# Two transformer layers in float32: the second layer's opening woven into its attention stage

### What does this kernel compute?

```python
# layer 0: causal attention, 16 heads of 64, low-rank keys and values; feed-forward with blockwise FP4
x  = x + L0_attn(xn) + L0_ffn(xn)
xn = layernorm(x)
# layer 1, attention: 16 heads of 8, 1024 x 1024 scores for each of 4 sequences, no mask
q, k, v = (xn @ w.T + b for w, b in ((wq, bq), (wk, bk), (wv, bv)))
attn = softmax(q @ k.T / sqrt(8) + rel_bias[bucket(k_pos - q_pos)])
a = (attn @ v) @ wo.T + bo
# layer 1, feed-forward, 128 -> 512 -> 128
ternary = lambda w: w + (clip(round(w / s), -1, 1) - w)      # s = mean(|w|)
f = gelu(xn @ ternary(W1).T + b1) @ ternary(W2).T + b2
x = x + a + f
```

### What was edited?

Stage C disappears. Its weights and its bias tables are prepared in stage A: the ternary weights, the split of the bias tables and the rows of ones by Pool, the sums of absolute values by ScalarE, the transposes as four kinds of extra group in A's order. Stage D now starts with the normalising (ordered by sequence: A is mean and subtraction, B the sum of squares, C the scaling), the projections as sixteen tasks of the score ring, then 32 cycles in each of which TensorE does one up product, none to two score tasks of the first quad's maxima, and a quarter of a down product. The low parts of q and k, and the biases added to x, are computed by Pool. The saves of q and k have two sets of buffers; the band of bias tables is fetched at the head of D's queue, ahead of the saves.

```diff
 # stage A
-                groups = []
+                groups = [("bias", 0, 0), ("bias", 1, 0), ("w4", 0, 0)]
                 for b in range(B):
                     groups += [("xn", b, 0), ("xn", b, 1), ("lat", b, 0), ("lat", b, 1), ("xq", b, 0), ("xq", b, 1)]
-                groups += [("gate", 0, 0), ("up", 0, 0), ("down", 0, 0)]
+                    if b == 0:
+                        groups += [("abs", 0, 0)]
+                groups += [("w1", 0, 0), ("w2", 0, 0), ("gate", 0, 0), ("up", 0, 0), ("down", 0, 0)]
...
+                    nc.gpsimd.memset(rows[:, :], 0.0).then_inc(rows_step, 1)
...
+                    nc.gpsimd.tensor_scalar(wq_all[:, :], wq_all[:, :], HS ** -0.5, None, ALU.mult).then_inc(wq_scaled, 1)
...
+                    for i, w in enumerate((W1_raw, W2_raw)):
+                        inv = tinv[:, i:i + 1]
...
+                        nc.gpsimd.tensor_scalar(ta[:, :], w[:, :], inv, 0.5, ALU.mult, ALU.is_gt).then_inc(t_step, 1)
+                        nc.gpsimd.tensor_scalar(tb[:, :], w[:, :], inv, -0.5, ALU.mult, ALU.is_lt).then_inc(t_step, 1)
...
+                        nc.gpsimd.tensor_tensor(tc_[:, :], ta[:, :], tb[:, :], ALU.subtract).then_inc(t_step, 1)
...
 # stage D, queue of SyncE
-                    load_rows(sp, qs[0], 0, 0, (q_hi, q_hi, q_lo, q_lo))
+                    fixed_rows(sp, 0)
...
+                                for diag, x0, x1 in ((1, x_from(f), P), (0, P, x_from(f) + BAND_W)):
+                                    sp.dma_start(band[own, f, :, :, x0 - x_from(f):x1 - x_from(f)].rearrange("r h k x -> r (h k) x"),
...
+                    def save(b):
+                        for m, (hi, lo) in enumerate(((q_hi, q_lo), (k_hi, k_lo))):
+                            sp.wait_ge(lo_done, 2 * b + m + 1)
+                            sp.dma_start(hi[b], qk_out[b % 2][m][0][:, :].bitcast(F32)).then_inc(qk_saved[b % 2][m], 16)
+                            sp.dma_start(lo[b], qk_out[b % 2][m][1][:, :].bitcast(F32)).then_inc(qk_saved[b % 2][m], 16)
+
+                    save(0)
+                    fixed_rows(sp, 1)
+                    for m in range(2):
+                        sp.wait_ge(qk_saved[0][m], 32)
+                    load(0, 0)
+                    save(1)
+                    load(0, 1)
+                    save(2)
+                    save(3)
...
 # stage D, Pool
+                    for b in range(B):
+                        for m in range(2):
+                            pool.wait_ge(qk_evac[m], 2 * b + 2)
+                            nc.gpsimd.tensor_tensor(qk_out[b % 2][m][1][:, :], qk_f[m][:, :], qk_out[b % 2][m][0][:, :].bitcast(F32), ALU.subtract)\
+                                .then_inc(lo_done, 1)
...
 # stage D, TensorE
-                    for u in range(MU):
-                        m_score(0, u - 2 * MU - XT, 0, 0, u)
-                    nm_transpose(0)
+                    for kind, b in CT:
+                        if kind == "T":
+                            turned(b)
+                        elif kind == "V":
+                            values(b)
+                        else:
+                            queries_or_keys(kind, b)
+                    for f in range(FC):
+                        up(0, f)
+                    for k in range(CYCLES):
+                        t, j = k // FC, k % FC
+                        if t + 1 < FT:
+                            up(t + 1, j)
+                        if k == M_IN_CYCLE.index(1):
+                            pe.wait_ge(band_in, 256)
+                        for u in m_in_cycle(k):
+                            m_score(0, u - 2 * MU - XT, 0, 0, u)
+                        if k == NM_CYCLE:
+                            nm_transpose(0)
+                        down(t, j)
...
 # stage D, ScalarE
+                        nc.scalar.activation(qk_f[m][:, :], slot[pos % RING][:, :], ACT.Identity, bias=bqk[:, m:m + 1], scale=scale).then_inc(qk_evac[m], 1)
+                        nc.scalar.activation(qk_out[b % 2][m][0][:, :], slot[pos % RING][:, :], ACT.Identity, bias=bqk[:, m:m + 1], scale=scale)\
...
 # stage D, VectorE
+                    for name in ("A0", "A1", "B0", "C0", "B1", "A2", "C1", "B2"):
+                        ln(name)
+                    add_bias_v(0)
...
+                    for k in range(CYCLES):
+                        if k and k % FC == 0:
+                            add_down(k // FC - 1)
+                        for u in m_in_cycle(k):
+                            m_max(0, u - 2 * MU - XT, u)
```

More of the change, by code:

```diff
@@ L60, in two_layers @@
         eps_col = sb("eps_col", [P, 1])
+        HEADS = rel_bias.shape[1]
+        HD1 = C // HEADS
+        QUADS = HEADS // 4
+        HALF = P // 2
+        PAIR_MM = 48
+        SHIFT = PAIR_MM
+        NZ = B * QUADS
+        F = W1.shape[0]
+        FC = F // P
+        SPAN = 3 * P
+        PARTS = 3
+        BAND_W = HALF + 112
+        x_from = lambda f: HALF * (1 - f)
+        m_from = lambda f: 16 + HALF * (1 - f)
+        q_hi, q_lo, k_hi, k_lo = (nc.dram_tensor(n, (B, C, T), F32).ap() for n in ("q_hi", "q_lo", "k_hi", "k_lo"))
+        step_rows = nc.dram_tensor("step_rows", (HEADS, 16, T), F32).ap()
+        x_vals = nc.dram_tensor("x_vals", (2, 2, HEADS // 2, PARTS, SPAN), BF16)
+        m_vals = nc.dram_tensor("m_vals", (2, 2, HEADS // 2, SPAN), BF16)
+        w4T = sb("w4T", [C, 4, P])
+        W1T = sb("W1T", [C, F])
+        W2T = sb("W2T", [P, FC, C])
+        rows = sb("rows", [P, 2 * T])
+        flipb = sb("flipb", [P, 2, P], BF16)
         L0 = ExitStack()
@@ L159, in _ @@
                                                 base=0, pattern=[[HS, 2], [-1, P]], channel_multiplier=1).then_inc(fold_set, 1)
+                    pool.wait_ge(fold_set, 6)
+                    nc.gpsimd.memset(ones[:, :], 1.0).then_inc(flip_step, 1)
+                    nc.gpsimd.memset(flip[:, :, :], 0.0).then_inc(flip_step, 1)
+                    pool.wait_ge(flip_step, 2)
+                    for a in range(2):
+                        half = flip[a * HALF:(a + 1) * HALF, :, :]
+                        nc.gpsimd.affine_select(out=half, in_=half, compare_op=ALU.not_equal, fill=1.0,
+                                                base=-(P - 1), pattern=[[HALF, 2], [1, P]], channel_multiplier=1).then_inc(flip_step, 1)
@@ new lines, in _ @@
+                    pool.wait_ge(flip_step, 4)
+                    nc.gpsimd.tensor_copy(flipb[:, :, :], flip[:, :, :])
+                    nc.gpsimd.memset(rows[:, :], 0.0).then_inc(rows_step, 1)
+                    qrow = rows[:, 0:T].rearrange("p (i t) -> p i t", t=P)
+                    for n, o in enumerate((32, 40, HALF + 32, HALF + 40)):
+                        pool.wait_ge(rows_step, n + 1)
+                        nc.gpsimd.affine_select(out=qrow, in_=qrow, compare_op=ALU.not_equal, fill=1.0, base=-o,
+                                                pattern=[[-1, TPB], [0, P]], channel_multiplier=1).then_inc(rows_step, 1)
@@ new lines, in _ @@
+                    for a in range(2):
+                        pool.wait_ge(rows_step, 5 + a)
+                        nc.gpsimd.affine_select(out=rows[:, T:2 * T], in_=rows[:, T:2 * T], compare_op=ALU.not_equal, fill=1.0, base=-(a * HALF + SHIFT),
+                                                pattern=[[0, T]], channel_multiplier=1).then_inc(rows_step, 1)
+                    pool.wait_ge(w_in, 64)
+                    nc.gpsimd.tensor_scalar(wq_all[:, :], wq_all[:, :], HS ** -0.5, None, ALU.mult).then_inc(wq_scaled, 1)
@@ new lines, in _ @@
+                    pool.wait_ge(rows_step, 7)
+                    pool.wait_ge(wq_scaled, 1)
+                    pool.wait_ge(grp_free, group_at["bias", 1, 0] + 1)
+                    for diag, at in ((0, SPAN - 2), (1, 0)):
+                        nc.gpsimd.tensor_scalar(offs[:, diag, :, :], vals[:, :, :], vals[:, 0, at:at + 1], None, ALU.subtract).then_inc(off_step, 1)
+                    pool.wait_ge(off_step, 2)
+                    nc.gpsimd.tensor_copy(m_part[:, :, :], offs[:, :, 1, :]).then_inc(off_step, 1)
@@ L161, in _ @@
+                    pool.wait_ge(d_step, 4)
+                    for r in range(2):
+                        nc.gpsimd.memset(steps_sb[:, r, 0:T].bitcast(F32), 0.0).then_inc(steps_set, 1)
+                        nc.gpsimd.tensor_scalar(steps_sb[:, r, T:2 * T], ones[0:HEADS, 0:1].broadcast_to([HEADS, T]), dcol[:, 2 + r:3 + r], None, ALU.mult).then_inc(steps_set, 1)
                 @blockA.vector
@@ L209, in _ @@
                             pe.wait_ge(grp_free, g - 7)
-                        if kind == "xn":
+                        if kind == "bias":
+                            pe.wait_ge(bias_in, 32)
+                            last = nc.tensor.matmul(bank[0:HEADS, 0:SPAN], rb[:, :], oh[:, b, :], start=True, stop=True)
+                        elif kind == "w4":
+                            pe.wait_ge(w_in, 64)
+                            pe.wait_ge(w1_in, 96)
```

(122 more changed lines are left out.)

623 lines of the change are left out of this document (234 added, 389 removed).

### Where does the old version spend its time?

The page is one execution under the profiler, slowest core; times in us unless marked ns, Lnnn a source line. Parts: engine busy times, 40 slices in busy tenths (PEclk is TensorE's granted clock), DMA queues, the critical chain, the costliest instruction groups (busy, mean ns, idle before and its releaser), DMA issues. The chain is left out here.

```text
span 2459.6 us, 49734 instructions
## 1 busy us (share of the span) xinstructions
PE 2194.9 (89%) x19395; PEld 1361.0 (55%) x19395; DVE 1697.8 (69%) x2092; ACT 1373.1 (56%) x2167; POOL 143.8 (6%) x291
## 2 busy tenths in 40 slices
PE   3699999999999999999999658589998999999998
PEld 2466666666666666766666435334444444444444
DVE  8677676767676767677777852387776787677771
ACT  3355555556566565656565514046665666566666
POOL 0101010101010100101010210000000000000000
PEclk8799999999999999999999878689999999999999
DMA  2000000000000000000000062231111110111000
GB/s 78 1 0 0 0 0 0 0 0 0 0 0 0 0 0 0 0 0 0 0 0 0 18 99 103 52 53 19 32 23 28 19 19 19 29 36 19 10 2 10
DMA packets 41101, 41.18 MB, mean 17 GB/s; under 512 B 21393, under 2 KB 33633, under 8 KB 40865
## 3 DMA queue, kind: packets, MB, share of 16 engines
q1 hardware_dynamic: 38904, 36.87, 7.0%
q0 software_dynamic: 640, 1.15, 0.4%
q10 hardware_dynamic: 1448, 1.61, 0.4%
HBM read 26.60 MB, written 11.63 MB: 16 GB/s over the span
## 5 line engine op out<-in xcount | busy, mean ns | idle before, releaser
L1549 DVE TENSOR_REDUCE nm_half<-slot 128x2 f32<-128x1024 f32 x512 | 605.3, 1222 | 188.0 <-PE slot L1398 144.6
L1531 ACT ACTIVATE pT<-slot 128x1024 f32<-128x1024 f32 x512 | 505.7, 1026 | 331.4 <-PE slot L1481 277.7
L636 ACT ACTIVATE prob<-slot,negmax 128x1024 f32<-128x1024 f32 (+6 forms) x448 | 317.1, 719 | 221.5 <-DVE negmax L683 145.3
L488 PE MATMUL slot<-k_hl,q_hl 64*128 64x512 f32 (+3 forms) x2560 | 349.7, 365 | 68.7 <-ACT prob L636 66.3
L488 PEld LDWEIGHTS slot<-k_hl,q_hl 64*128 64x128 f32 x2560 | 255.1, 191 | 110.4 <-ACT prob L636 45.3
L505 PEld LDWEIGHTS slot<-ident,prob 128*128 128x128 f32 x2304 | 254.4, 141 | 87.9 <-issue 61.9
L1393 PE MATMUL slot<-ks,qs 48*128 48x512 f32 x1024 | 255.2, 496 | 51.0 <-DMA ks<-rows 25.1
L505 PE MATMUL slot<-ident,prob 128*128 128x128 f32 x2304 | 288.4, 275 | 0.0
L372 DVE COPY probT<-slot 128x768 f32<-128x768 f32 (+1 forms) x192 | 166.8, 869 | 160.0 <-PE slot L505 157.2
L517 PE MATMUL yspace<-probT,v_sb 128*64 128x512 f32 (+3 forms) x1536 | 275.9, 494 | 0.0
L1447 PE MATMUL yspace<-pT,v 128*32 128x512 f32 x2048 | 267.6, 604 | 1.6 <-ACT y_raw L1518 0.8
(11 more groups left out here) (237 smaller groups left out, 2539.5 us busy)
## 6 DMA issues: line engine op xcount, KB each, us to landing
qs<-q_hi SPq DMA_DIRECT2D x64, 64.0 KB
qs<-q_lo SPq DMA_DIRECT2D x64, 64.0 KB
ks<-k_hi SPq DMA_DIRECT2D x60, 64.0 KB
ks<-k_lo SPq DMA_DIRECT2D x60, 64.0 KB
x_tok<-in_L_attn_x_dram SPq DMA_DIRECT2D x4, 512.0 KB, 7.4
q_hi<-qk_out SPq DMA_DIRECT2D x4, 512.0 KB, 3.3
q_lo<-qk_out SPq DMA_DIRECT2D x4, 512.0 KB, 4.2
k_hi<-qk_out SPq DMA_DIRECT2D x4, 512.0 KB, 4.2
```

What stands on the lines that cost most here:

```text
L488: last = nc.tensor.matmul(own_ps[a][:, o:o + m], q_hl[hq][own, i * P:(i + 1) * P], k_hl[hk][own, o:o + m], start=(k == 0), stop=(k == 3 an ...
L636: last = nc.scalar.activation(prob[a][:, p_at(i, 0, w)], ps[:, o:o + w], ACT.Exp, bias=negmax[:, i, a:a + 1], accum_out=sums[:, i, a:a + 1])
L1531: nc.scalar.activation(pT[hp][m % PT_DEEP][:, :, :], slot[at["x", n] % RING][:, :].rearrange("p (j t) -> p j t", t=BANK), ACT.Exp)\
L1549: nc.vector.tensor_reduce(nm_half[:, h, :, p * TPB + i], slot[pos % RING][:, :].rearrange("p (a t) -> p a t", t=BANK), AX.X, ALU.max, nega ...
```

### How fast was the old version?

| | |
|---|---|
| median of 3 runs | 2460.36 us (2459.05 to 2473.87) |
| the profiled execution's own time, and its span | 2461.43 us, 2459.6 us |
| TensorE (PE) busy | 2194.9 us, 89% |
| VectorE (DVE) busy | 1697.8 us, 69% |
| ScalarE (ACT) busy | 1373.1 us, 56% |
| GpSimd (POOL) busy | 143.8 us, 6% |
| first instruction of stage C on VectorE (sum of x) | 1391.33 us |
| TensorE busy from 1500 to 1520 us (dense layers) | 20.00 us, granted clock 1.00 |
| up products of the dense layers, L1146, x48 and x16 | 21.6 us and 9.1 us |
| idle of VectorE before the casts of q and k (L1011) | 26.8 us, for saves to DRAM 25.7 |
| first copy of stage A's last quantised weights (ACT L193) | 77.02 us |
| scaling of the query weights at the head of B (POOL L380) | 2.78 us |

### What did the forecast say?

The second layer's opening counts in full: projections to 1435, 18 us of stall to 1453, 86 us of weave, some 6 for the clock, shift at about 1546, 71 us saved; small net cost at the beginning; 2390 us, between 2368 and 2414.

### Did it help?

The edit saved 2.8% of the run time.

| | kernel before | changed kernel |
|---|---|---|
| median time, first comparison | 2459.7 us | 2392.72 us, ratio 0.9721 (0.9697 to 0.9746) |
| median time, second comparison | 2467.06 us | 2399.93 us, ratio 0.973 (0.970 to 0.976) |
| span of the profiled run, mean granted clock | 2459.6 us, 0.954 | 2398.2 us, 0.967 |
| Pool busy | 143.8 us | 204.8 us |
| first product of stage B (first layer's attention) | 83.82 us | 97.07 us |

The changed kernel is 67 us faster. "The opening" is here the stretch from the second layer's first sum of x on VectorE to the moment when the shift (the row maxima of the first quad, `qs<-nmT`) has landed and the attention proper can start.

The account below looks back on a forecast made before the run.

Parts of the forecast that it names:

- What bounds the opening before: Second layer's start, 225.6 us: its end holds a 16.5 us fetch and 36.3 us of maxima on VectorE, TensorE at 0.50 clock.
- The projections: Second layer's opening: ScalarE's passes, squares and copies take 26 us; with waits between engines they end about 44 us in, at 1435.
- The stall for the band and the refetched quad: Before the first score task: waiting for the bias band and a saved, refetched first quad, to about 1453, 18 us.
- The weave with its shift: 32 woven cycles: dense layers about 57 us plus score tasks 29 us, 86 us; some 6 for the clock; shift at about 1546.
- a clock that must rise: TensorE in the weave: some 6 us added to the 86 us while its clock rises again.
- The beginning: First layer's start, set by VectorE: Pool's new work and extra copies cost 2 to 5 us; query-weight scaling gives back about 2.8.
- The strongest way to slower: TensorE at half clock through the weave, 172 us instead of 86; with Pool slowing VectorE's quantising by 20 us, 2495 us.

### Why was the prediction right in its total, and where its steps missed?

The forecast was 2390 us, between 2368 and 2414, and faster; the measured median was 2392.72. The direction and the main mechanism were right: time taken out of the second layer's opening, the stretch from its first sum of x to the landing of the first quad's row maxima, counts in full. That the total came so close was in part luck: the opening became 10 us shorter than forecast, and the first layer's beginning 11 us or more longer.

**The main cause.** The opening was shortened from 225.5 to 144.6 us, by 80.9 us, while the first layer's beginning took 13.25 us more (first product of the attention stage at 97.07 instead of 83.82 us). The difference, 67.7 us, is close to the 67.0 us between the medians. (In the two profiled executions themselves the spans differ by 61.4 us, because the first layer's attention, the same program in both, took 8.1 us longer in the changed kernel's, at a mean granted clock of 0.97 there instead of 0.99, and the rest of the second layer 1.7 less. What set that clock stayed open.) The 80.9 us fall into four parts by the runs, each measured in another neighbour of the two kernels, so they add up only roughly:

- Weaving the first maxima into the dense layers: 21.5 us. With the 32 score tasks put behind the dense layers again the opening was 166.1 us, VectorE reduced alone for 36.21 us, and the kernel took 2422.21 us, 1.2% more than the changed one by ratio.
- Hiding the fetch of the first quad from DRAM: 16.6 us. With the maxima behind the dense layers and the fetch held back as well, TensorE waited that long between the last dense product and the first score product. The opening grew by only 10.1 us over that with the maxima alone put behind, since the saves then went out sooner and gave 6.9 us back. In the kernel before the wait was 25.1 us, with a barrier between two stages in it.
- Taking the preparation of weights and tables off VectorE: 14.3 us. With that arithmetic left out of the kernel before, and zeros filled in by Pool, its opening was 211.2 us and its time 15 us lower.
- The rest, 80.9 - 21.5 - 16.6 - 14.3 = 28.5 us, is by subtraction the normalising and the projections in order of sequence, the second set of buffers for the saves (in the kernel before VectorE waited 25.7 us for saves ahead of its casts, in the changed kernel ScalarE 8.8 us), and the barrier between the two stages. No run undid any of that alone, so this third of the gain is argued and not shown.

**What bounds the opening before: right.** The prediction read a 16.5 us fetch and 36.3 us of maxima with VectorE alone from the chain of waits, and both proved to be on the path by coming back when they were undone.

**The projections: missed by 12 us, and by 14 to the first up product.** They were to end 44 us into the opening, from ScalarE's 26 us of passes and the waits between engines, with the dense layers right behind. ScalarE's last pass ended 55.9 us in, and the first long up product came 58.0 us in. The sum left out the queue: the save of the second sequence stood behind a blocking wait for the first save and the 16 issues of the first fetch, and ScalarE waited 8.8 us for the buffers. With that save alone moved forward the last pass ended 48.7 us in, the up product came 50.8 us in, and the opening was 7.6 us shorter. In the changed kernel's chain of waits Pool's low parts and biases also stand ahead of that save, with 12.6 us (4.67 + 3.30 + 4.63); with the save moved the chain has no Pool from 1435 us on. It goes from ScalarE's passes (1.11 and 1.01 us) to its copy of the transposes (1.03 us) and TensorE's two products (2.00 us) and back, in series. Of the 6.8 us still missing from the forecast, 2.1 lie between ScalarE's last pass and the up product (1.28 us of a table load of ScalarE, 0.70 us for the first gelu), which the sum did not have. The other 4.7 will for the most part be that alternation; no run took it apart.

**The stall for the band and the refetched quad: did not occur.** 18 us were put down for it, ahead of the whole weave. The first score task ran at 1483.63 us, in its turn; TensorE had no wait for a DMA ahead of it. Between the first long up product and the first score task stand 13.0 us of dense products (1470.66 to 1483.63), and these shelter the fetch, whose issues began at 1449.41 us. It was not only the lateness of the projections that hid it: with the one save moved forward the first score task ran 63.4 us into the opening instead of 71.0, and TensorE still did not wait for a DMA. The two steps together were forecast as 62 us to the weave and measured as 58.0, again two misses against each other.

**The weave with its shift: too dear by 6.5 us.** It was 86 us for TensorE's work, 6 more for a clock that must rise, and about 1 for the last column's shift. Measured are 86.5 us from the first long up product to the landing of the shift (1470.66 to 1557.19). The score tasks were too dear. They were priced at 0.9 us from the loop, where twelve band products follow each pair; in the maxima a task has four band products or none and took some 0.52 us in the chain of waits, so 32 tasks cost about 12 us less. One woven cycle took 2.38 or 2.55 us (starts of the quarter down products at 1484.17, 1486.55, 1489.10). The dense layers were too cheap: alone they took 68.8 us in the run with the maxima put behind them, where the sum had 57 and 6 for the clock. The 6 us for the clock were nearly right. The granted clock was 0.50 from 1470.66 to 1481 us, behind 9.5 us in which TensorE stood idle, and the four up products that run there ahead of the first down product, two matmuls each, took 2.08 us each against 1.02 in the weave, 4.2 us more in all; from 1484 us on it was 1.00. And the last two reductions, the transpose and the shift took 5.7 us (1551.48 to 1557.19), not 1.

**The beginning: missed by 11 us or more.** The prediction gave Pool's work and the extra copies 2 to 5 us and took 2.8 us back for the scaling of the query weights. The last copy of the first stage ends 16.2 us later (93.77 against 77.56 us), and the head of the next stage is 3.0 us shorter, so that half was right. Of the 13.25 us net, 8.9 went when nearly all of Pool's arithmetic was left out. The step that failed is the price of Pool's work. The sum had it in the 2 to 5 us, together with the copies; a slowing of VectorE's quantising by 20 us stood only in the prediction's way to a slower kernel. In the one stage that VectorE sets, that slowing was most of the loss. 4.4 us remained without it (88.20 against 83.82 us), for the loads, the extra groups of transposes and copies and Pool's remaining fills, which no run told apart. Two instructions of each engine in the timeline of the changed kernel (start us, us, engine, line):

```profile
59.04 1.59 POOL L292 TENSOR_TENSOR ta<-tc,W_raw 128x512 f32<-128x512 f32 x1
...
59.55 2.17 DVE L1728 TENSOR_TENSOR tmp_s<-tmp_u,tmp_e 128x1024 f32<-128x1024 f32 x1
...
60.71 2.12 POOL L294 TENSOR_TENSOR W_raw<-ta,W_raw 128x512 f32<-128x512 f32 x1
...
61.75 2.17 DVE L1729 TENSOR_TENSOR tmp_s<-tmp_s,tmp_e 128x1024 f32<-128x1024 f32 x1
```

VectorE's 2.17 us is 1.23 us when Pool is quiet. Each of the two begins inside an instruction of Pool and ends 1.09 us after that one's end (61.72 after 60.63, 63.92 after 62.83), as if it had begun its work only then. The Trainium skill, in "SBUF — State Buffer", section "Who interferes with whom", says that the two engines share a port pair as an exclusive lock, that a VectorE instruction contends for it in a two-port mode, or with two SBUF inputs while the one of Pool reads, and that a reduction never does. The traces agree: over the stage the multiply took 1846 ns in the mean beside Pool's arithmetic and 1225 ns without it, the reduction 1210 and 1209 ns.

**The strongest way to slower did not come.** It was TensorE at half clock through the weave, which would have made the 86 us 172. From 1520 to 1540 us TensorE was busy for 20.00 of 20 us at a granted clock of 1.00, and only the four up products ahead of the first down product ran at 0.50. With the maxima put behind the dense layers the half clock came back in them: 0.55 and 0.50, with TensorE busy for 15.59 and 13.82 of 20 us in matmul records.

### What carries over to other kernels?

Where one stage leans on one engine and the next on another, look for a way to run them in one: here the 32 reductions of VectorE vanished under TensorE's dense layers, which was worth 21.5 us, and TensorE's granted clock was 1.00 where it had been 0.50. Count what an idle engine does to its neighbour before moving work to it: Pool's arithmetic gave VectorE hardly a wait that a profile would name (2.0 us in the whole stage) and still cost the stage set by VectorE 8.9 us. And read a DMA queue as a program in order: one save behind a blocking wait held up ScalarE for 8.8 us and was worth 7.6 us of the opening when moved by a few lines.

### What did the runs show of the hardware beyond what was expected?

An instruction on few elements can be stretched as much beside Pool as one on many. In the run with Pool's arithmetic left out, one Pool fill of a tile of 16 partitions still stretched an operation of VectorE on 64 elements, between a reduction and its fellow of the same size (start us, us, engine, line):

```profile
60.50 1.20 DVE L1699 TENSOR_REDUCE blk<-xn_tok 128x64 f32<-128x1024 f32 x1
60.63 3.50 POOL L276 MEMSET steps_sb<- 16x4096 f32 x1 [30.14 <-DVE dcol L304]
...
61.73 2.45 DVE L1700 TENSOR_SCALAR blk<-blk 128x64 f32<-128x64 f32 x1
...
64.22 0.20 DVE L1701 TENSOR_SCALAR blk<-blk 128x64 f32<-128x64 f32 x1
```

It took 2.45 us instead of 0.20 and ended with the fill (60.63 + 3.50 = 64.13 us), though the fill had only 16 partitions; the reduction beside it kept its 1.20 us. A multiply of two tiles (128 x 1024) beside another Pool fill, of 2.06 us, kept its 1.22 us in the same run: beside a fill it was the one-input operation that was stretched.
